# Four transposing loads moved to later steps of an attention and feed-forward kernel on eight cores

## The diff under test

The four `turn_rows` move from steps 101, 117, 133 and 149 to steps 140, 154, 170 and 187. Each `store_turned` now follows its load by 8 steps and not by 10.

```diff
 BY_POOL = 96
-TURN_AT = 101
+TURN_AT = (140, 154, 170, 187)
...
-            for i in range(4):
-                if n == TURN_AT + 16 * i:
-                    turn_rows(i)
-                if n == TURN_AT + 16 * i + 10:
-                    store_turned(i)
+            if n in TURN_AT:
+                turn_rows(TURN_AT.index(n))
+            if n - 8 in TURN_AT:
+                store_turned(TURN_AT.index(n - 8))
```

## The computation

```python
def reference(x, ln_w, wq, wk, wv, wo, w_gate, w_up, w_down, s_gate, s_up, s_down):
    xn = _layernorm(x)                                   # x: 1 x 16384 x 2048
    # attention: 16 heads of 128, 4 key heads, block-local window of 512
    h = xn * rsqrt(mean(xn * xn) + 1e-6) * ln_w
    q, k, v = rotate(h @ wq), rotate(h @ wk), h @ wv
    s = softmax(where(band, q k^T / sqrt(128), min)) v @ wo
    # feed-forward on int8 weights, hidden 2048, inner 8192
    f = (silu((xn @ w_gate) * s_gate) * ((xn @ w_up) * s_up)) @ w_down * s_down
    return x + s * silu(f)
```

## The kernel as it stood

| what | us |
|---|---|
| time, median of 3 runs | 3330.51 (3329.25 to 3516.57) |
| profiled execution: time | 3314.89 |
| profiled execution: span of the slowest core (core 7) | 3313.3 |
| spans of cores 0 to 6 | 3288.7, 3311.0, 3310.5, 3287.0, 3284.8, 3293.3, 3287.4 |
| core 7: TensorE busy | 3181.8 (96% of the span) |
| weight slices between 440 and 860 us, issue to landing, min / median / max | 8.1 / 9.8 / 51.5 |
| the four transposing loads into `lnwb`, issue to landing, min / median / max | 8.4 / 11.4 / 71.4 |
| PE wait of 16 to 17 us on a ptp instruction between 400 and 860 us | one on cores 1 (16.9), 2 (16.6) and 7 (16.9), none on the others |

### Its profile

The page is one execution under the profiler, slowest core; times in us unless marked ns, Lnnn a source line. Parts: engine busy times, 40 slices in busy tenths (PEclk is TensorE's granted clock), DMA queues, the critical chain, the costliest instruction groups (busy, mean ns, idle before and its releaser), DMA issues.

```text
span 3313.3 us, 54616 instructions; the slowest of 8 cores (3284.8 to 3313.3 us)
## 1 busy us (share of the span) xinstructions
PE 3181.8 (96%) x17536; PEld 1576.7 (48%) x17536; DVE 2290.0 (69%) x3379; ACT 956.3 (29%) x1690; POOL 620.6 (19%) x558
## 2 busy tenths in 40 slices
PE   4988879999999999999999999999999999999997
PEld 3555555556544444444444444444444444444443
DVE  5488757777567665776666677788656766766677
ACT  3577767777311111110110111122111101101111
POOL 2555412111000000003002101223100030021026
PEclk8999989999999999999999999999999999999999
DMA  8544396335552232225224325677422252243257
GB/s 226 127 108 114 86 94 150 84 71 135 126 169 82 89 129 101 89 87 187 83 90 153 127 90 160 253 248 259 160 102 89 88 183 86 90 153 127 90 184 286
DMA packets 116128, 443.70 MB, mean 134 GB/s; under 512 B 57872, under 2 KB 58128, under 8 KB 66576
## 3 DMA queue, kind: packets, MB, share of 16 engines
q0 software_dynamic: 35088, 247.51, 24.2%
q1 hardware_dynamic: 80768, 192.70, 19.1%
HBM read 285.02 MB, written 83.89 MB: 111 GB/s over the span
## 4 chain that ended last, share of the span: by engine, by line
PE 88%; issue 3%; DVE 2%; ACT 2%; DMA 2%; POOL 1%; another core or an unknown queue 0%; DVEq 0%; POOLq 0%; ACTq 0%; SPq 0%
PE bk L706 71%; PE pj L616 10%; PE ptp L651 2%; PE pv L669 2%; DMA x<-x 2%; PE scw L635 1%; PE pj L607 1%; ACT pt L1302 1%; DMA acc<-acc_scr 1%; PE pje L616 1%; PE pje L607 0%; DVE sc L917 0%; ACT p L1295 0%; PE scw L641 0%; PE scw L640 0%
## 5 line engine op out<-in xcount | busy, mean ns | idle before, releaser
L706 PE MATMUL bk<-xb,wqd 128*128 128x512 bf16 x3072 | 704.5, 379 | 0.0
L1376 ACT ACTIVATE dh<-bk 128x512 f32<-128x512 f32 x200 | 119.3, 596 | 1330.3 <-PE bk L706 1330.3
L706 PE MATMUL bk<-xb,wp 128*128 128x512 bf16 x2048 | 483.8, 379 | 0.0
L706 PEld LDWEIGHTS bk<-xb,wqd 128*128 128x128 bf16 x3072 | 300.6, 98 | 362.4
L706 PE MATMUL bk<-xb,wr 128*128 128x512 bf16 x2048 | 464.2, 379 | 0.0
L616 PE MATMUL pj<-xn2T,wring 128*128 128x512 bf16 x1728 | 412.7, 383 | 1.2 <-DVE t L888 1.2
L706 PE MATMUL bk<-fb,wqd 128*128 128x512 bf16 x1536 | 354.0, 380 | 5.9 <-DVE acc L1095 5.9
L706 PEld LDWEIGHTS bk<-xb,wr 128*128 128x128 bf16 x2048 | 200.4, 98 | 241.7
L706 PEld LDWEIGHTS bk<-xb,wp 128*128 128x128 bf16 x2048 | 200.4, 98 | 241.6
L1757 POOL DMA_DIRECT2D wr<-wgu x128 | 68.6, 536 | 1312.5 <-PE bk L706 1298.3
L917 DVE TENSOR_REDUCE sc<-scw 128x1 f32<-128x640 f32 x256 | 209.3, 818 | 142.2 <-PE scw L641 141.4
(11 more groups left out here) (123 smaller groups left out, 3773.4 us busy)
## 6 DMA issues: line engine op xcount, KB each, us to landing
wr<-wgu POOLq DMA_DIRECT2D x128, 1024.0 KB, 5.0
wr<-wd POOLq DMA_DIRECT2D x64, 1024.0 KB, 5.1
acc_scr<-acc SPq DMA_DIRECT2D x32, 1024.0 KB, 4.4
acc<-acc_scr SPq DMA_DIRECT2D x32, 1024.0 KB, 8.7
wring<-wq POOLq DMA_DIRECT2D x16, 1024.0 KB, 10.5
y<-acc SPq DMA_DIRECT2D x16, 1024.0 KB, 4.4
x<-x SPq DMA_DIRECT2D x14, 1024.0 KB, 7.2
xn_scr<-xn SPq DMA_DIRECT2D x16, 512.0 KB, 5.8
```

Of the source, the lines that this page charges most:

```text
L706: ins = pe.matmul(ps[:], left[:, k, :], right(u, blk, k), start=(start and k == 0), stop=(k == 7), skip_group_check=True)
L1376: s.activation(dh[u % 3][:, 0, :], x_bank(u)[:], AF.Copy, bias=0.0, scale=1.0).then_inc(x1_done, 1)
```

## A guess before measuring

TensorE was taken as the bound. Removing stalls of 16.91 + 3.87 = 20.8 us, less 1 us for a small remaining collision, gave a forecast gain of 20 us: 3310 us, between 3298 and 3335 us.

## On the chip

The kernel now needs 0.84% less time.

The changed kernel takes 3301.79 us (median of 4 runs) against 3329.88 us (median of 4 runs) for the kernel before. The ratio is 0.9916, with a 95% interval of 0.9894 to 0.9937: it is faster by about 28 us (21 to 35 us by the interval).

What follows compares the result with a forecast made beforehand.

Steps and rivals of the forecast that it cites:

- The cause is the first transposing load: On SyncE's queue from 433.21 us: the first transposing load collides with a weight slice and two reloads, stalling TensorE on cores 1, 2, 7.
- What TensorE waited for: Core 7 at 464.52 us: TensorE's 16.91 us stall, set beside a weight slice that took 51.5 us to land.
- The 3.87 us that the forecast added to the stall: Core 7 at 496.67 us: a second TensorE standstill inside the first transposing load, counted as gained if the stall goes.
- The size: Slow cores gain 16.91 + 3.87 = 20.8 us; 1 us off for a small remaining collision; forecast gain 20 us.
- The lower clock after the stall: After TensorE's idle time on slow cores: a lower clock is part of the 25.9 us between cores 6 and 7.
- The new place: Loads moved to 3 to 4 steps behind a slice's issue, about 2.7 us a step, so most slices have landed.
- The other side, a new stall through the stores of the O tiles: First load stalls some 60 us behind step 137's reloads, blocking O stores; TensorE waits some 17 us more, about 3345 us.

## Afterwards

### Why the prediction was right, and where it was not

**The cause is the first transposing load, and the gain comes from it alone: right.** The forecast said that the first load, beside the reloads of the attention output and the weight slices, stalls TensorE on some cores. With the first load alone put back to its old place the kernel took 3327.6 and 3329.7 us, the old time. With it there but the reloads issued behind it, 3304.0 us, ratio 0.992. With it and the reloads in their old places but the weight slice issued about 20 us later, the ratio was 0.992 too, and so it was with the load waiting until the reloads had landed. The main cause of the gain is thus the removal of a pile-up of three kinds of transfer near 430 to 445 us: the two reloads, the transposing load directly behind them, and a weight slice some 9 us later. In the pile-up the load needs 55 to 78 us to land on the slower core of each pair and 21 to 51 us on the other, against 11 to 17 us in its new place, and the cores whose TensorE stops inside a group lose up to 30 us by it. The forecast named both partners of the load; neither of them alone is enough.

**What TensorE waited for: the forecast read it too loosely.** It set the stall beside a weight slice that took 51.5 us to land, as if that were the missing thing. The slice was not needed yet. TensorE stopped after two of five transposes of one group, where the program has no wait; what looks like its instruction queue had started no packet for 38 us, against 9 to 14 us without the pile-up, and TensorE went on about 2 us after the next packet. All 17 such stalls on 24 cores with the pile-up have this order, and 40 cores without the pile-up have none; no run took the instruction fetch away by itself, so this link rests on the order in the traces. A second victim was a store of the attention output: one core of the kernel before stood for 4.9 us because such a store took 34 us to land. The 3.87 us that the forecast added to the stall is of this kind. ScalarE waited for a store on GpSimd's queue that took 50.4 us to land, and TensorE itself stood for 2.36 us of it.

**The size: 20 us forecast, 28 us measured (21 to 35).** The term that was mis-sized is the stall itself, taken as 16.91 + 3.87 = 20.8 us from the one profiled execution of the kernel before. For that execution it was, if anything, too large: from its slowest core to the slowest of the changed kernel's profiled execution it is 15.6 us. But that execution was a mild one. It took 3314.9 us, while the timed ones behind the ratio took 3326 to 3331 us. The stall differs from core to core and execution to execution, and the metric takes the worst of eight. With the first load back in the pile-up one core lost 28.3 us in two such stalls, another in a like run 30.5 us. In the 13 later executions of the kernel before that were used for the ratios the slowest core's span was 3311 to 3347 us, on seven different cores, while the fastest core took 3284 to 3291 us. The forecast had the unevenness before its eyes, three cores with the stall and five without, and the distance between the profiled time and the median, 15.6 us as well, and did not ask what a run with a worse core would lose. That it came within 8 us is in part luck: a stall read too large for its own execution was taken off the time of worse ones.

**The lower clock after the stall: right in kind, small in size.** Between 440 and 520 us core 7's granted clock averaged 0.87, and 1.00 afterwards; while TensorE stood, between 470 and 480 us, the granted clock was 0.50, which is the 1.2 GHz level, and it was back at 1.00 from 485 us. The matmuls right behind the stall ran at that rate: eight projection matmuls took 3.40 us and later 1.89 us, so 1.5 us were lost there, and the eight behind the second wait took 3.14 us. The forecast read 25.9 us between cores 6 and 7 as the stall and its clock. Some 7 us of it are neither: in the changed kernel, without a stall, the cores of a pair still end 6.7 to 8.1 us apart.

**The new place: right in effect, wrong in reason.** The forecast counted 2.7 us a step and put the first load 3 to 4 steps behind a weight slice. SyncE's queue does not keep step: the load of "step 140" was issued at 525.3 us, right behind the second reloads, 16 us behind one slice and 8 us ahead of another. It did no harm there: the two reloads landed in 5.0 and 7.3 us, before the slice was issued, where the first two took 12.7 and 20.7 us beside the load and 9.4 and 12.5 us without it. On the core with the longest overlap, the slice came 1.9 us before the last reload landed, and the load still landed in 17.2 us. That moving the load to step 107 changed nothing (ratio 0.9995) has the same reason: it was still issued 1.1 us behind the reloads.

**The other side, a new stall through the stores of the O tiles: only a trace of it.** It was put at 17 us (which on 3330 us makes 3347 and not 3345 us). On two cores TensorE waits 2.3 to 2.4 us for an `srow` buffer, on five 1.1 to 2.5 us for a slice of wo, and on the others for neither. The first load holds SyncE's queue for 8 to 12 us and not for the 60 us that this way needed.

### What to carry to other kernels

Ask of a stall on an in-order engine first where in its program it sits: inside a group of instructions without a wait, it is no data dependence, and the instruction queue's own packets are the place to look, since other DMA traffic can go with a hole in them, here of 25 to 43 us. A step number in a queue's program is not a time: before a transfer is moved "away" from another, read in the timeline when it was issued. And when a stall strikes some cores only, one profiled execution can give a wrong gain, here 15.6 us from profile to profile against 28 us, because the metric takes the worst core of each run.

### What the runs showed of the hardware

Three kinds of transfer, any two of them harmless together, made the packets of q1 about six times slower: 58 packets per us against 368. The packets of q0, the queue of the weight slices and the stores of the attention output, took 1.7 times as long each (0.92 us against 0.53 us, an estimate from the queue's share of the DMA engines), yet the weight slices landed after up to 53 us and the stores after up to 56 us. The instruction packets came late and were not slow themselves (0.9 us).

Within each pair one core had it worse, and it was always the one whose load was issued later in its own span. Each core's times run from its own first instruction, so this is no order in common time. With the first load alone put back, issue and landing were:

| pair | earlier in its span | later in its span |
|---|---|---|
| 0, 1 | 429.3 us, landed in 26.8 us | 436.0 us, landed in 76.0 us |
| 2, 3 | 432.6 us, 33.7 us | 436.3 us, 55.6 us |
| 4, 5 | 432.2 us, 51.4 us | 434.7 us, 65.4 us |
| 6, 7 | 429.7 us, 29.5 us | 433.6 us, 73.8 us |

It was so in all four pairs of three different kernels (the kernel before, this one, and the one with the load at step 107), 12 of 12. The later core was the slower one before the pile-up already: its wk slice, issued 5 us ahead of the load, landed in 10.8 to 12.0 us, that of the other core in 8.4 to 9.5 us. The Trainium skill, "Trainium Architecture — The Big Picture", section "The hierarchy (trn2)", lists cores 0 and 1, 2 and 3 and so on as sharing one HBM stack. The pairs of the table agree with that; whether the memory is where the packets queue up was not tried, and which part of the chip makes three transfers crawl where two don't stays open.
